# Selective scan: one unit in eight is weighed and added on VectorE instead of GpSimd

### What is the reference?

```python
dA = jnp.exp(dt[..., None] * A)
dBx = B_mat[:, :, None, :] * dt[..., None] * x_ssm[..., None]

def step(h, inp):
    dA_t, dBx_t, C_t = inp
    h = dA_t * h + dBx_t
    y_t = jnp.einsum('bds,bs->bd', h, C_t)
    return (h, y_t)
...
y = jnp.swapaxes(ys, 0, 1) + D_param * x_ssm
y = y * jax.nn.silu(z)
out = jnp.einsum('ble,de->bld', y, W_out)
```

### What was edited?

VectorE weighs and pairs unit 3 of every eight (units 3, 11, 19 and 27 of a batch, 16 in all), in its order right behind the scan of the unit that follows. GpSimd does the other seven in the order it had, and passes over that one. TensorE and the loads of C wait on semaphores of either engine.

```diff
+DVE_PART = 3
+
+
+def dve_units(s):
+    return (s + PARTS_D - DVE_PART) // PARTS_D
...
-                    pe.wait_ge(sem("paired"), s + 1)
+                    if part == DVE_PART:
+                        pe.wait_ge(sem("paired_dve"), dve_units(s))
+                    else:
+                        pe.wait_ge(sem("paired"), s + 1 - dve_units(s))
...
-                    pool.wait_ge(sem("weighed"), s + 1)
+                    pool.wait_ge(sem("weighed"), s + 1 - dve_units(s))
...
-                for s in range(B * NH + 1):
-                    if s < B * NH:
-                        weigh(s)
-                    if s:
-                        pair(s - 1)
+                mine = [s for s in range(B * NH) if s % PARTS_D != DVE_PART]
+                weigh(mine[0])
+                for last, s in zip(mine, mine[1:]):
+                    weigh(s)
+                    pair(last)
+                pair(mine[-1])
...
+                def weigh_and_pair(s):
+
+                    b, n = divmod(s, NH)
+                    if n < PARTS_D:
+                        dve.wait_ge(sem(f"c_{DVE_PART // 2}_loaded"), 16 * (b + 1))
+                    dve.wait_ge(sem("scanned"), s + 1)
+                    hs = h[:, s % RING, :, :]
+                    dve.tensor_tensor(hs, hs, c_all[:, HS * DVE_PART:HS * (DVE_PART + 1), :], ALU.mult)\
+                        .then_inc(sem("weighed_dve"), 1)
+                    dve.wait_ge(sem("weighed_dve"), dve_units(s))
+                    dve.tensor_tensor(hs[:, 0, :], hs[:, 0, :], hs[:, 1, :], ALU.add).then_inc(sem("paired_dve"), 1)
...
                     if live(b):
                         scan(s)
+                    if 0 <= s - 1 < B * NH and (s - 1) % PARTS_D == DVE_PART:
+                        weigh_and_pair(s - 1)
```

More of the change, by code:

```diff
@@ L506, in _ @@
                         if c:
-                            sp.wait_ge(sem("weighed"), NH * c - PARTS_D + 2 * (g + 1))
+                            done = NH * c - PARTS_D + 2 * (g + 1)
+                            sp.wait_ge(sem("weighed"), done - dve_units(done - 1))
+                            sp.wait_ge(sem("weighed_dve"), dve_units(done - 1))
                         sp.dma_start(c_all[:, 4 * g:4 * g + 4, :], rows[4 * g:4 * g + 4, :].partition_broadcast(P))\
```

### What did one profiled run look like?

How to read it: one execution, slowest core, us unless ns; L and a number is a source line. 1 busy time by engine, 2 the same in 40 slices (tenths; PEclk the granted TensorE clock), 3 DMA queues, 4 the chain that set the end, 5 groups by cost and what they waited for, 6 DMA issues and landing times. The chain is left out here.

```text
span 3354.5 us, 55175 instructions
## 1 busy us (share of the span) xinstructions
PE 2512.6 (75%) x21854; PEld 1944.3 (58%) x21854; DVE 1789.3 (53%) x4137; ACT 944.2 (28%) x1784; POOL 1159.2 (35%) x827
## 2 busy tenths in 40 slices
PE   4889898768744788877008888929996597979797
PEld 2567676545544677765004555616664486868796
DVE  2677767633447544323323456502324797887964
ACT  2674655222320122211005445502221111112010
POOL 0779788800000355432740000000000344445463
PEclk9999999888967999989558888859997798989898
DMA  3010101010000599993340000050200000000000
GB/s 109 1 51 1 51 1 51 1 67 27 13 26 13 185 349 328 325 236 109 105 143 8 2 2 2 1 223 4 75 1 0 1 3 2 2 2 2 2 2 27
DMA packets 100590, 214.05 MB, mean 64 GB/s; under 512 B 14708, under 2 KB 55928, under 8 KB 97912
## 3 DMA queue, kind: packets, MB, share of 16 engines
q1 hardware_dynamic: 78776, 151.95, 13.0%
q0 software_dynamic: 16528, 53.17, 5.8%
q10 hardware_dynamic: 5040, 5.47, 0.5%
HBM read 181.01 MB, written 29.53 MB: 63 GB/s over the span
## 5 line engine op out<-in xcount | busy, mean ns | idle before, releaser
L2360 POOL TENSOR_TENSOR pr_hot_w<-pr_hot_tile,pr_w_parts 128x512 bf16<-128x512 bf16 x192 | 324.5, 1715 | 259.2 <-DVE pr_hot_tile L2443 259.2
L550 DVE TENSOR_TENSOR_SCAN ssm_h<-ssm_dA,ps 128x1024 f32<-128x1024 f32 x128 | 290.8, 2280 | 142.8 <-PE ps L256 120.3
L525 POOL TENSOR_TENSOR ssm_h<-ssm_h,ssm_c_all 128x1024 f32<-128x1024 f32 x128 | 309.7, 2419 | 156.2 <-DVE ssm_h L550 155.9
L1904 POOL DMA_INDIRECT moe_xg<-x_rows_scratch,moe_token_row x192 | 189.6, 987 | 303.9 <-PE ps L1929 167.6
L256 PEld LDWEIGHTS ps<-ssm_diag_b,ssm_uT 128*128 128x128 f32 x2048 | 253.8, 197 | 59.2 <-issue 43.5
L2231 PE MATMUL ps<-pr_xT_old,pr_down 128*128 128x128 f32 x2048 | 251.0, 284 | 26.5 <-issue 16.9
L256 PE MATMUL ps<-ssm_diag_b,ssm_uT 128*128 128x128 f32 x2048 | 257.1, 280 | 11.3 <-DVE ssm_h L550 11.3
L2231 PEld LDWEIGHTS ps<-pr_xT_old,pr_down 128*128 128x128 f32 x2048 | 244.1, 199 | 34.3 <-issue 33.3
L1945 PE MATMUL ps<-moe_xgT,moe_weights 128*128 128x128 f32 x1536 | 206.1, 291 | 72.8 <-DMA moe_weights<-L_ffn_experts_dram 68.6
L1945 PEld LDWEIGHTS ps<-moe_xgT,moe_weights 128*128 128x128 f32 x1536 | 191.6, 203 | 86.9 <-issue 51.6
L2258 PE MATMUL ps<-pr_up,pr_act_h 128*128 128x256 f32 x1024 | 233.1, 390 | 9.4 <-DVE pr_act_h L2458 9.4
(11 more groups left out here) (333 smaller groups left out, 4500.8 us busy)
## 6 DMA issues: line engine op xcount, KB each, us to landing
moe_weights<-L_ffn_experts_dram SPq DMA_DIRECT2D x192, 384.0 KB, 6.1
y_rows_scratch<-moe_y SPq DMA_DIRECT2D x96, 256.0 KB, 6.6
ssm_c_all<-xdbl_scratch SPq DMA_DIRECT2D x16, 1024.0 KB, 4.7
ga_cT<-ctx_T_dram SPq DMA_DIRECT2D x4, 1601.0 KB, 6.7
ca_cT<-ctx_T_dram SPq DMA_DIRECT2D x4, 1601.0 KB
ca_cN<-ctx_dram SPq DMA_DIRECT2D x4, 1536.0 KB
sa_flipped<-rel_rows_scratch SPq DMA_DIRECT2D x1, 4096.0 KB, 12.9
pr_down<-L_ffn_down_T_dram POOLq DMA_DIRECT2D x1, 4096.0 KB, 19.4
```

Source lines behind the costliest of these rows:

```text
L525: pool.tensor_tensor(hs, hs, c_all[:, HS * part:HS * (part + 1), :], ALU.mult)\
L550: dve.tensor_tensor_scan(h[:, s % RING, :, :].rearrange("p s t -> p (s t)"), dA[:, s % RING, :, :].rearrange("p s t -> p (s t)"), ps[:, HS ...
L1904: pool.indirect_dma_start(xg[:, i % RX, :], None, x_rows[:, :], bass.IndirectOffsetOnAxis(ap=token_row[:, i:i + 1], axis=0))\
L2360: last = pool.tensor_tensor(hot_w[:, r % 2, part, :, :], hot_tile[:, r % 2, :, :], w_parts[:, part, q, c * CG:(c + 1) * CG].unsqueeze(2) . ...
```

### How fast was the old version?

| | before |
|---|---|
| profiled execution, us | 3356.41 |
| its span, us | 3354.5 |
| PE busy, us | 2512.6 (75%) |
| DVE busy, us | 1789.3 (53%) |
| POOL busy, us | 1159.2 (35%) |
| ACT busy, us | 944.2 (28%) |

### What did the forecast say?

The prediction took the scan stage as a ring between four engines, GpSimd having the longest work per unit but never holding the end alone. Terms +10.5, +9, +9 and -3 gave +25.5 us: 3370 us, range 3348 to 3388.

### What happened to the run time?

Slower: a run takes 2.4% more time than it did.

The changed kernel took 3428.86 us (median of 4 runs, 3421.38 to 3437.42), the kernel before 3345.56 us beside it: ratio 1.0238, 95% interval 1.0197 to 1.0279, so slower by some 80 us (83.3 by the medians). The profiled execution has a span of 3425.3 us, against 3354.5.

The account below looks back on a forecast made before the run.

Parts of the forecast that it names:

- The order matters more than the load: Scan stage: GpSimd pairs the unit ahead of VectorE's one scan later, so TensorE, taking sums in order, waits longer there.
- unit 11, ahead of the convolution, first three batches: VectorE's new work stands ahead of the first convolution: 4.0 less 0.5 us in three batches, +10.5 us.
- unit 19, one scan later, first three batches: TensorE already waits for GpSimd here; one scan later is about 3 us, three times: +9 us.
- units 3 and 27 of the first three batches, and the last batch, about 1 each: The remaining VectorE units, counted as nine, at about 1 us each: +9 us.
- waits that absorb some of it: Existing waits in the scan stage take up part of the added time: -3 us.
- The cost of VectorE's own work: VectorE's multiply of 1024 elements and add of 512: 4 us per unit estimated, 3 to 5.3.
- The load taken off GpSimd: Sixteen units' weighing and pairing leave GpSimd, 16 x 3.77 = 60 us; about 1 us more per unit on GpSimd.

### Why was the prediction right in direction and wrong in size?

The prediction was 3370 us, 25.5 us over the time before, with a range up to 3388; the change took 3428.86 us, about 80 us more than the kernel before beside it. The direction was right; the sum was less than a third of what came.

**The main cause of the loss is the order of GpSimd's instructions.** GpSimd multiplies the states of a unit by C (it weighs the unit), and adds the two (it pairs the unit) only after it has weighed the next unit that is its own. Where the unit between went to VectorE (units 3, 11, 19 and 27 of each batch of 32), that next one is now two units on. GpSimd therefore holds a finished unit back until a later scan has ended, and TensorE, which takes the sums in order, stands still: ahead of these 16 sums it waited 60.5 us in all, where it had waited 9.1. With only that order changed, so that GpSimd pairs at once, and VectorE's work as it was, the kernel took 3361.6 us, 0.31% over the kernel before instead of 2.38%. With the order kept and VectorE's multiply and add left out it took 3405.31 us, still 1.52% over. The prediction named this mechanism ("The order matters more than the load"), so the step that failed is the price that its sum put on it: about 3 us at unit 19, and about 1 us at units 3 and 27 and in the last batch.

**The price per unit.** The sum priced VectorE's units one by one. Measured is how much longer the eight units from there on took than before, by the starts of their scans, in us:

| term of the sum | counted | measured |
|---|---|---|
| unit 11, ahead of the convolution, first three batches | 10.5 | 15.1 |
| unit 19, one scan later, first three batches | 9 | 28.2 |
| units 3 and 27 of the first three batches, and the last batch, about 1 each | 9 | 31.7 |
| waits that absorb some of it | -3 | none seen |

The measured rows make up the 75.1 us by which the stage grew. In the third row the sum counted nine units where there are ten. In the second and third rows, which hold most of the miss, two things were missing:

- The wait was longer than one scan. At unit 19 of the third batch GpSimd idled for 4.34 us. Then its multiply took 3.24 us, because VectorE's multiply ran at the same time (with VectorE's work left out it took 2.35 there), and the pair followed. TensorE waited 5.70 us where it had waited 1.27. At each of the four places of the last batch it waited 4.82 us, where it had waited 0.6 to 1.1.
- TensorE's clock was in no term of the sum. Behind that gap at unit 19 the granted clock was 0.52 of full from 526 to 540 us, near 1.2 GHz, and 32 matmuls took 6.87 us instead of 3.97. Together with the sum ahead of them and the 16 matmuls behind, they took 12.31 us instead of 8.11. So of the 8.9 us that this place cost, 4.4 are the longer wait and 4.2 the lower clock. With repeated matmuls put into the gaps the clock stayed at 1.00 there, the 32 took 3.65 us, and the kernel took 3411.18 us: 17.7 us less by the medians, though the sums came no sooner. The Trainium skill, "TensorE: Matmul & The Clock Gate", section "What's actually happening", says of the clock that "the default state is throttled, and activity releases the throttle"; the trace agrees, with 0.52 behind the empty gap and 1.00 behind the filled one.

**The cost of VectorE's own work** was sized well: 4 us estimated, 3.92 measured (1.20 for the multiply, 2.72 for the add). As a cause it comes second: the same work at the same places in the kernel before, on an idle buffer, cost 0.95%, and it costs most ahead of the convolution (6.6 us in the third batch). There it is enough to make the loss: with GpSimd pairing at once that place still cost some 15.5 us in three batches.

**The load taken off GpSimd** was counted as 60 us and about 1 us per unit given back. Its busy time fell by 40 us, from 1159.2 to 1119.2, so 20 came back as stretching, close to that. What the relief is worth in time no run shows by itself. VectorE's work cost 0.95% with all units left on GpSimd and 0.31% with GpSimd relieved and pairing at once, so it may be worth some 0.6% once the order is right.

**The 3 us that gaps were to absorb** did not appear in the stage's total: TensorE's wait for the pairs grew from 64.7 to 113.1 us, and it was busy 19.3 us longer with the same matmuls.

### What carries over to other kernels?

When one item of a pipeline is handed to another engine, look at what stands behind it in the first engine's order: an operation deferred by one item is now deferred by two, and an engine downstream that takes results in order pays for it. Here letting the first engine do that operation at once left 7.6 of the 75.1 us that the stage had lost. Price a new wait on TensorE twice, once as the wait and once as the matmuls behind it at the lower clock; at unit 19 of the third batch the two grew by 4.4 and 4.2 us. A view of totals shows neither: GpSimd was busy 40 us less, and the stage grew by 75.

### What was not expected of the hardware?

Two operations on VectorE and GpSimd that both read two SBUF operands did not slow each other evenly. VectorE's multiply, begun at 522.52 us, took 1.20 us, its usual time; GpSimd's, begun at 522.68, took 3.24 us where 2.35 is usual. VectorE's add came next at 523.75 and took 2.72 us, ending 0.55 us after GpSimd's multiply (525.92 and 526.47 us), although 512 elements take 0.69 us in a quiet place. The Trainium skill, "SBUF — State Buffer", section "Who interferes with whom", says that a VectorE instruction with two SBUF inputs contends with a GpSimd instruction that reads SBUF, and that issue order decides which of them blocks; the trace agrees with these times.

The clock's price could be as large as what the wait itself had grown by (4.2 and 4.4 us at unit 19). In the last batch it was smaller: TensorE waited 4.82 us for the pair at 654.28 us, and the next 16 matmuls took 3.62 us instead of 1.95. Shorter waits were followed by a lower clock as well: one of 3.07 us, ahead of the sum at 488.53 us, by 0.74 from 488.5 to 495 us, and in the kernel before one of 1.27 us by 0.83 from 474 to 484 us.
